# Two attentions in a four-layer kernel: row-normed probabilities and plain transposes replaced by products with diagonal matrices

## The diff under test

The probabilities are no longer multiplied by the reciprocals of their sums. Instead a diagonal matrix of the reciprocals is made for each head, as the identity times the reciprocal of the row: by GpSimd in the first attention (128 x 512 elements a unit where the norming had 128 x 1024) and by ScalarE in the second (128 x 128 a head where the norming had 128 x 256). Each transpose becomes an f32 product of the unnormed block of probabilities with the head's diagonal matrix, which transposes and norms in one. The diagonal matrices lie in buffers of their own; all waits and semaphores stay.

```diff
--- before.py
+++ after.py
@@ -87,6 +87,7 @@
         vpad = sb("a_vpad", [P, 2, TB, NH0, 32])
         prob = sb("a_prob", [P, 4, G, S])
         probT = sb("a_probT", [P, 4, TB, G, P])
+        diag = sb("a_diag", [P, 4, G, P])
         oT = sb("a_oT", [P, C, S])
         y = sb("a_y", [P, TB, D])
         yn = sb("a_yn", [P, TB, D])
@@ -221,8 +222,8 @@
                 for i in range(UNITS):
 
                     pool.wait_ge(rtot_done, UNITS * b + i + 1)
-                    r = rtot[:, i, :].unsqueeze(2).broadcast_to([P, G, S])
-                    nc.gpsimd.tensor_tensor(prob[:, i % 4], prob[:, i % 4], r, ALU.mult).then_inc(normed, 1)
+                    r = rtot[:, i, :].unsqueeze(2).broadcast_to([P, G, P])
+                    nc.gpsimd.tensor_tensor(diag[:, i % 4], ident[:].unsqueeze(1).broadcast_to([P, G, P]), r, ALU.mult).then_inc(normed, 1)
                     if i == 0 and ahead >= 1:
                         mask_bias(b + 1, 1 - k)
                     if i in (3, 4, 5) and behind >= 2:
@@ -431,7 +432,7 @@
 
                     pe.wait_ge(pT_done[k], UNITS * b + i)
                     for j in range(G):
-                        ins = nc.tensor.transpose(ps_t[k][:, j, :], prob[:, i % 4, j, k * P:(k + 1) * P], ident[:])
+                        ins = nc.tensor.matmul(ps_t[k][:, j, :], prob[:, i % 4, j, k * P:(k + 1) * P], diag[:, i % 4, j, :], start=True, stop=True)
                     ins.then_inc(pT_ready[k], 1)
 
             def pv(b, kv, pair):
@@ -1689,6 +1690,7 @@
         qT = sb("c_qT", [P, C, S])
         prob = sb("c_prob", [P, TB, NH1, S])
         probT = sb("c_probT", [P, TB, TB, NH1, P])
+        diag = sb("c_diag", [P, TB, NH1, P])
         encT = sb("c_encT", [P, TB, C, P])
         top = sb("c_top", [P, TB, NH1])
         ntop = sb("c_ntop", [P, TB, NH1])
@@ -1816,7 +1818,7 @@
             def normalise(b, t):
                 act.wait_ge(m["rtot_done"], TB * b + t + 1)
                 for n in range(NH1):
-                    ins = nc.scalar.activation(prob[:, t, n], prob[:, t, n], ACT.Copy, scale=rtot[:, t, n:n + 1])
+                    ins = nc.scalar.activation(diag[:, t, n], ident[:], ACT.Copy, scale=rtot[:, t, n:n + 1])
                 ins.then_inc(m["normed"], 1)
 
             def p_T(b, t):
@@ -1937,7 +1939,7 @@
 
                     pe.wait_ge(pT_done[k], TB * b + t)
                     for n in range(NH1):
-                        ins = nc.tensor.transpose(ps_t[k][:, n, :], prob[:, t, n, k * P:(k + 1) * P], ident[:])
+                        ins = nc.tensor.matmul(ps_t[k][:, n, :], prob[:, t, n, k * P:(k + 1) * P], diag[:, t, n, :], start=True, stop=True)
                     ins.then_inc(pT_ready[k], 1)
 
             def pv(b, t):
```

## The computation

```python
# first attention (layer 0), 16 heads of 16
attn = jnp.einsum('nqhd,nkhd->nhqk', qh, kh)
attn = jnp.where(mask, attn, -jnp.inf)
attn = jax.nn.softmax(attn / jnp.sqrt(jnp.asarray(D, attn.dtype)), axis=3)
out = jnp.einsum('nhql,nlhd->nqhd', attn, vh).reshape(B, S, D)
...
# second attention (layer 2), 4 heads of 64, one key and value head
logits = jnp.einsum('BTKGH,BSKH->BKGTS', q, k, preferred_element_type=jnp.float32)
masked = jnp.where(mem_mask[:, None, None, None, :], logits, MASK_FILL)
probs = jax.nn.softmax(masked, axis=-1).astype(x.dtype)
enc = jnp.einsum('BKGTS,BSKH->BTKGH', probs, v).reshape(B, T, NUM_HEADS, HEAD_DIM)
```

## The kernel as it stood

| what | value |
| --- | --- |
| time, median of 3 runs | 977.86 us (973.75 to 981.28) |
| profiled execution: its own time, its span | 977.37 us, 975.3 us |
| busy over the span | PE 74%, PEld 54%, VectorE 66%, ScalarE 51%, GpSimd 54% |
| transposes of the first attention, first to last start | 43.9 to 297.6 us, 512 matmul instructions |
| transposes of the second attention, first to last start | 734.1 to 897.0 us, 128 matmul instructions |
| TensorE's idle time, 55 to 295 us, behind VectorE's maxima | 7.9 us |
| TensorE's idle time, 55 to 295 us, behind ScalarE's copy of the turned context | 7.2 us |
| GpSimd's waits for VectorE's reciprocals, 60 to 370 us | 87.8 us |
| TensorE's idle time behind ScalarE's norming, 735 to 900 us | 49.9 us in 7 waits |

### One profiled run, no edit

The page is one execution under the profiler, slowest core; times in us unless marked ns, Lnnn a source line. Parts: engine busy times, 40 slices in busy tenths (PEclk is TensorE's granted clock), DMA queues, the critical chain, the costliest instruction groups (busy, mean ns, idle before and its releaser), DMA issues. The chain is left out here.

```text
span 975.3 us, 17980 instructions
## 1 busy us (share of the span) xinstructions
PE 721.4 (74%) x4974; PEld 531.5 (54%) x4978; DVE 643.1 (66%) x2330; ACT 497.2 (51%) x1327; POOL 522.2 (54%) x534
## 2 busy tenths in 40 slices
PE   5889988998973752559999999996645656567567
PEld 3456655565542641348888888885633434445323
DVE  3467677877772679835665666564667887775595
ACT  2487677767761236934444444432425444444554
POOL 2165667666755110057777777773876777750002
PEclk9799999999996795569999999998777777878797
DMA  9220211010000570027777877775932333320002
GB/s 263 66 54 2 55 55 51 6 55 1 2 1 15 185 247 15 7 75 232 227 236 233 240 237 237 236 222 171 292 97 71 93 94 95 93 59 1 1 0 87
DMA packets 88033, 107.53 MB, mean 110 GB/s; under 512 B 14432, under 2 KB 77344, under 8 KB 87968
## 3 DMA queue, kind: packets, MB, share of 16 engines
q1 hardware_dynamic: 72608, 58.50, 19.2%
q0 software_dynamic: 15360, 48.25, 17.7%
HBM read 76.84 MB, written 29.88 MB: 109 GB/s over the span
## 5 line engine op out<-in xcount | busy, mean ns | idle before, releaser
L1131 POOL DMA_INDIRECT e_xg<-normed_rows,e_ids x192 | 182.9, 953 | 57.6 <-issue 51.8
L225 POOL TENSOR_TENSOR a_prob<-a_prob,a_rtot 128x1024 f32<-128x1024 f32 x64 | 121.2, 1893 | 116.2 <-DVE a_rtot L563 116.2
L1748 POOL DMA_INDIRECT c_yg<-expert_rows,slot_u x128 | 129.2, 1009 | 37.6 <-issue 37.3
L299 ACT ACTIVATE a_prob<-a_prob,a_ntop 128x256 f32<-128x256 f32 x256 | 126.3, 496 | 9.1 <-DVE a_ntop L559 9.1
L1242 DVE TENSOR_SCALAR e_y<-e_ps_y,e_weight 128x256 f32<-128x256 f32 x192 | 83.5, 480 | 55.4 <-PE e_ps_y L1206 55.4
L1195 PE MATMUL e_ps_h<-e_xgT,e_wsel 128*128 128x128 f32 x768 | 98.0, 282 | 9.8 <-issue 8.9
L1195 PEld LDWEIGHTS e_ps_h<-e_xgT,e_wsel 128*128 128x128 f32 x768 | 90.6, 194 | 26.6 <-issue 26.5
L1162 ACT ACTIVATE e_hT<-e_ps_h 128x256 f32<-128x256 f32 x96 | 36.8, 383 | 124.6 <-PE e_ps_h L1195 124.5
L555 DVE CUSTOM_DVE_ANT_0 a_prob<-a_ps_s,a_mbias 128x256 f32<-128x256 f32 x256 | 92.8, 419 | 8.9 <-PE a_ps_s L424 8.9
L1206 PE MATMUL e_ps_y<-wdown,e_hT 128*128 x384 | 90.8, 380 | 0.0
L567 DVE COPY a_probT<-a_ps_t 128x512 f32<-128x512 f32 x64 | 43.7, 683 | 64.5 <-PE a_ps_t L434 63.3
(11 more groups left out here) (301 smaller groups left out, 1452.1 us busy)
## 6 DMA issues: line engine op xcount, KB each, us to landing
expert_rows<-e_y SPq DMA_DIRECT2D x48, 512.0 KB, 3.8
wup<-in_L_ffn_W_up_dram SPq DMA_DIRECT2D x16, 512.0 KB, 5.2
wdown<-in_L_ffn_W_down_dram SPq DMA_DIRECT2D x4, 2048.0 KB, 8.8
e_xg<-normed_rows,e_ids POOLq DMA_INDIRECT x192
a_ctxb<-in_ctx_dram SPq DMA_DIRECT2D x8, 256.0 KB
normed_rows<-r_xn SPq DMA_DIRECT2D x8, 256.0 KB, 2.5
c_ctxb<-in_ctx_dram SPq DMA_DIRECT2D x2, 1024.0 KB, 7.6
c_yg<-expert_rows,slot_u POOLq DMA_INDIRECT x128, 2.8
```

The costliest lines, as they stand in the source:

```text
L225: nc.gpsimd.tensor_tensor(prob[:, i % 4], prob[:, i % 4], r, ALU.mult).then_inc(normed, 1)
L299: ins = nc.scalar.activation(prob[:, i % 4, j], prob[:, i % 4, j], ACT.Exp, bias=ntop[:, i, j:j + 1], scale=SCALE, accum_out=tot[:, i, j:j ...
L1131: nc.gpsimd.indirect_dma_start(xg[:, k, j, :], None, XN, bass.IndirectOffsetOnAxis(ap=ids[:, half, k * U + j:k * U + j + 1], axis=0)).then ...
L1748: nc.gpsimd.indirect_dma_start(yg[:, k, t, j, :], None, Y, bass.IndirectOffsetOnAxis(ap=slot_u[:, b * TB + t, j:j + 1], axis=0)).then_inc( ...
```

## Expected

The prediction took TensorE to set the pace in the first attention, and summed 978 + 46 (first attention) + 8 (second attention) to 1032 us, 8 times in 10 between 1010 and 1054; slower by over 1%: 0.93.

## Timing with the edit

The edit cost 4.4% of the run time.

With the change the kernel takes 1019.97 us (median of 4 runs, 1017.98 to 1022.34); before it took 977.63 us (median of 4 runs). The ratio is 1.0444, with a 95% interval of 1.0414 to 1.0474: slower by 4.4%.

What follows compares the result with a forecast made beforehand.

Steps and rivals of the forecast that it cites:

- GpSimd's shorter pass is worth little: First attention: halving GpSimd's elements frees a mostly waiting engine; TensorE idles behind its norming only 4.0 us in all.
- the way to a faster kernel that the prediction allowed for: First attention paced by the chain through norming: up to 0.25 us a unit gained, about 955 us; faster by over 1%: 0.03.
- The price of a product: First attention: eight products take 2.02 us, eight transposes 1.06 us, so 0.96 us more TensorE a unit, 61 us in all.
- Half of TensorE's idle time takes up part of it: First attention: of about 30 us of TensorE's idle time, half takes up added load.
- The first attention's term of +46 us: First attention: 61 us of added products less half the idle time, +46 us, between +31 and +61.
- The second attention's term of +8 us: Second attention: 1 us a batch from longer products, partly covered, +8 us, between 0 and +25.
- The first wrong step: Second attention: a unit's eight transposes take 1.97 us, as products nearly 4 us, so a batch gains up to 3.9 us.
- The second wrong step: Second attention: GpSimd's gathers, running nearly without a break, cover part of the added time; 1 us a batch put down.
- The prediction's 54 us: Both attentions together: the terms +46 us and +8 us added to 978 us.

## Looking back

### Why the prediction was right, and which of its terms were off

**The main cause.** An f32 transpose of a 128 x 128 block is one instruction on TensorE, an f32 product of the same shape two: for the same blocks of the first attention 512 instructions became 1024, and their busy time on TensorE rose from 71.7 to 129.9 us. With the products alone, norming kept as it was, the kernel took 1.0519 times the time of before (1.0489 to 1.0549), which is more than the whole change's 1.0444. TensorE paced the first attention before (224.50 of 253.70 us busy), and there the change costs 38.9 us; in the second attention the products lie in the chain from one batch to the next, and the change costs 8.6 us.

**GpSimd's shorter pass is worth little: right.** The prediction said that TensorE hardly waited for the norming. With the diagonal matrices made and the transposes kept, the first attention fell only from 253.7 to 249.9 us, and the whole kernel's ratio was 0.9949 (0.9919 to 0.9978). GpSimd's pass became 0.85 us shorter in each of 64 units, and its waiting grew instead. That also answers the way to a faster kernel that the prediction allowed for, a first attention paced by the chain through GpSimd's norming. Its 0.25 us a unit stood on no row: 0.9 us less of GpSimd against 0.96 us more of products in the same chain leave nothing to gain.

**The price of a product: right.** The prediction took 0.96 us a unit from products and transposes elsewhere in the kernel, by their pace. In the trace after, the products of a unit with a following score took 1.98 us from start to start (44.91 to 46.89 us), against 1.02 us for the transposes before (55.54 to 56.56 us). By the mean duration of one recorded instruction one would not see a pace: that is 285 ns for the transposes and 281 ns for the products, while eight transposes pass in 1.02 us, about 0.13 us each, because they overlap. The Trainium skill, page "Trainium Kernel Development and Optimization", section "Performance Expectations", calls matmul busy time a bad metric for how close a kernel is to roofline, because matmuls are pipelined. The trace agrees as to the pipelining, with those 285 ns against a pace of about 0.13 us.

**Half of TensorE's idle time takes up part of it: right in size, though the half was a guess.** TensorE's idle time in the first attention fell from 29.2 to 13.5 us, so 15.7 us were taken up, as the prediction let half of the slack do. It isn't that a reserve is used up first: with half of the blocks turned into products and the norming kept, the first attention became 22.1 us longer and the idle time fell to 21.6 us; with all of them it became 40.9 us longer, and the idle time fell to 14.9 us. The single waits don't shrink evenly. Over none, half and all of the products, TensorE waited 8.6, 4.9 and 2.0 us for VectorE's maxima, but 7.2, 7.2 and 4.4 us for ScalarE's copy of the turned context; only their sum falls in proportion to the added work. Why it does so was not tried.

**The first attention's term of +46 us was too large.** It came out at 38.9 us. The prediction reckoned with TensorE's full clock throughout, 61 us of added work less 15. TensorE's busy time grew by only 54.6 us, in part because the clock changed too: the granted clock over the stage rose from 0.97 to 0.99. At the end of the stage no projections of a next batch fill the gaps. There TensorE of the kernel before stands idle longer (1.60, 1.76 and 2.21 us at a time) and falls to its lower clock; with the products its gaps are shorter (0.98, 1.26 and 2.00 us) and it falls later. The windows of that end, before and then after, show it in the clock column (0.89 and 0.75 against 1.00 and 0.90):

```profile
270.00:285.00 15.00, 12.31 (x84) 7.82 (x84) 9.74 (x42) 9.01 (x32) 7.48 (x5) 0.89 0.00 1
285.00:297.60 12.60, 8.82 (x98) 6.63 (x96) 7.95 (x29) 7.70 (x26) 10.40 (x8) 0.75 0.01 1
```

```profile
300.00:315.00 15.00, 13.73 (x138) 10.18 (x139) 8.54 (x37) 8.98 (x32) 4.36 (x5) 1.00 0.01 2
315.00:332.70 17.70, 15.41 (x155) 13.04 (x152) 9.71 (x41) 10.13 (x35) 8.45 (x9) 0.90 0.00 1
```

By the two clocks, 0.03 of 253.7 us against 0.01 of 292.6 us, the kernel before lost an estimated 4.7 us more of full-speed time, of the 6.8 us that are missing (61.4 less 54.6). That counts time in which TensorE was idle anyway. Work that the change doesn't touch shows part of it directly: the products with the values took 35.1 us over the stage before and 33.7 us after.

```profile
L447 PE MATMUL a_ps_o<-a_probT,a_vpad 128*32 128x128 f32 x992 | 35.1, 283 | 1.1 <-DVE a_probT L567 0.6 <-ACT a_probT L293 0.5
L448 PE MATMUL a_ps_o<-a_probT,a_vpad 128*32 128x128 f32 x992 | 33.7, 276 | 2.3 <-DVE a_probT L568 2.0 <-ACT a_probT L294 0.3
```

This was read from the traces; no run changed the clock by itself, and the rest of the 6.8 us was not traced.

**The second attention's term of +8 us was met by luck: two of the steps to it were wrong, and they cancel.** The first wrong step was the price. The prediction let the transposes of both units of a batch take 1.97 us before and nearly 4 us as products, so that up to 3.9 us a batch be added; it had read one batch. The first unit's did go from 1.97 to 3.79 us in seven of the eight batches. The second unit's products took 2.05 us in every batch, where the transposes before had taken 1.09 to 1.97 us, 1.53 us on the mean. The longer work of the first unit goes with an earlier rise of the clock: in the three kernels with products there, all 24 second units took 2.05 us, the pace of the full clock, while in the three with transposes 6 of 24 took 1.09 us, that pace, and the other 18 took 1.26 to 1.97 us. From the first unit's start to the turning of the next input TensorE needed 7.29 us instead of 5.71 on the mean of seven batches, so 1.58 us more (7.43 instead of 5.88 in the one batch read closely). ScalarE's shorter pass starts it 0.49 us earlier after the last exponentials in that batch (1.42 us after them instead of 1.91). That leaves 1.1 us a batch; the batches became 1.07 us longer on the mean, and seven of these and 1.1 us at the last batch's two units make the 8.6 us.

The second wrong step was the cover. To come down from 3.9 us to 1 us a batch, with ScalarE's 0.5 us, GpSimd's gathers had to cover some 2.4 us. What they can cover is the time that TensorE waits for the next input to be normed, behind a root that GpSimd computes between its gathers: that was 2.1 us over the whole stage before, 0.3 us a batch, and none with the products. They limit rather what a shorter chain can win: with the shorter ScalarE pass and the transposes kept, that wait grew to 3.7 us and the stage gained only 0.6 us. The change in the second attention alone made the kernel slower by 0.85% (0.54 to 1.15%).

**The rest of the gap is not explained by the change.** The prediction's 54 us stand against 47.5 us in the two attentions and 42.3 us between the medians. Of the difference in the profiled executions, 3.8 us lie ahead of the first product, and 3.0 us of these are there before the first diagonal matrix is made at 34.9 us: eight projections took 2.00 us instead of 3.78. The clock column reads 1.00 for both, so the profile doesn't say why. It isn't the products: the same eight took 1.99 us in two kernels that have plain transposes in the first attention. Four traces with plain transposes there, or half of them plain, reach the first one at 42.9 to 44.7 us, two with products throughout at 40.1 and 41.1 us; whether that is chance stays open.

### What to carry to other kernels

Folding a scaling into a transpose was not free here: an f32 transpose is one instruction and an f32 product two, and that cost 0.96 us a unit on the engine that set the pace, to save 0.85 us on one that waited. Before moving work, read which engine is idle behind which: a pass of 1.89 us a unit that TensorE waited for during 4 us in all could give back about 4 us, not the 61 us that the products add. Don't charge an engine with added work in full, though: here idle time of about a ninth of the stage gave back a quarter of it, and where the stage fell to the lower clock the added work went with a higher one. And read more than one batch before you price a stage whose clock changes: the same eight transposes took 1.09 us in one batch and 1.97 us in another.

### What the runs showed of the hardware that was not expected

- Twice the instructions in nearly the same time: in one batch of the second attention, the second unit took 2.05 us with 16 instructions where it took 1.97 us with 8. The granted clock was 1.00 there and 0.50 before, as the clock had risen after the longer work of the first unit (0.24 us an instruction at the lower clock, 0.13 us at the higher). In other batches the transposes themselves ran at the higher clock, in 1.09 us.
- The f32 product of a 128 x 128 block with an identity or a diagonal matrix runs at the same pace for each recorded instruction as an f32 transpose, though its weight loads are longer (mean 194 ns against 146 ns). The Trainium skill, page "TensorE: Matmul & The Clock Gate", section "Part 4: PE-mode transpose", describes a transpose as a matmul in a transpose mode, with the data and an identity as operands; the trace agrees as to the operands, and the difference shows in the number of instructions, 512 against 1024 for the same blocks.
- ScalarE's copy of half the elements saved less than half: eight passes of 128 x 256 took 3.31 us, two times four of 128 x 128 took 2.56 us.
